# A norm's shift added to the residual rows in the first layer instead of the last conv layer, and weight folding moved beside the first layer

**Profiler page.** How to read it: one execution, slowest core, us unless ns; L and a number is a source line. 1 busy time by engine, 2 the same in 40 slices (tenths; PEclk the granted TensorE clock), 3 DMA queues, 4 the chain that set the end, 5 groups by cost and what they waited for, 6 DMA issues and landing times. The chain is left out here.

```text
span 8096.0 us, 134229 instructions
## 1 busy us (share of the span) xinstructions
PE 5149.8 (64%) x27083; PEld 3716.8 (46%) x27083; DVE 6143.2 (76%) x29320; ACT 4803.3 (59%) x13748; POOL 4914.7 (61%) x4939
## 2 busy tenths in 40 slices
PE   5003333338888768888577777765995667766771
PEld 2002222226666546666355555544554555555551
DVE  9706777738888758888478888885776868888886
ACT  0006878837777647777466666663554646666663
POOL 7767777647777467777275555515764435555553
PEclk8555555569999879999789888987998989898895
DMA  2334555524444334444243333434656733333330
GB/s 88 101 104 104 130 129 131 121 68 150 154 154 156 121 95 160 155 156 161 75 127 130 130 130 130 134 108 134 205 189 227 273 115 115 114 108 108 113 113 32
DMA packets 492515, 1062.21 MB, mean 131 GB/s; under 512 B 230557, under 2 KB 235996, under 8 KB 491734
## 3 DMA queue, kind: packets, MB, share of 16 engines
q1 hardware_dynamic: 340438, 771.87, 29.1%
q0 software_dynamic: 151424, 284.20, 13.3%
HBM read 557.72 MB, written 498.81 MB: 130 GB/s over the span
## 5 line engine op out<-in xcount | busy, mean ns | idle before, releaser
L1526 POOL DMA_INDIRECT xs<-tab,rec x1176 | 1148.6, 977 | 763.5 <-DVE cA L1668 290.4
L1528 POOL DMA_INDIRECT xd<-tab,rec x1176 | 1151.6, 979 | 358.5 <-issue 353.0
L1611 ACT ACTIVATE z<-p_a 128x512 f32<-128x512 f32 x1176 | 697.0, 593 | 544.3 <-PE p_a L1466 534.3
L1605 ACT ACTIVATE st<-xs,cb 128x128 f32<-128x128 f32 x2352 | 804.9, 392 | 223.1 <-DVEq L1717 223.1
L1466 PE MATMUL p_a<-ident,st 128*128 128x128 f32 x2352 | 510.4, 300 | 491.7 <-DVE st L1679 489.4
L1679 DVE SCALAR_TENSOR_TENSOR st<-st,cg 128x128 f32<-128x128 f32 x2352 | 721.7, 348 | 91.9 <-DVE norm L695 61.1
L1557 PE MATMUL p_a<-w_own,xt 128*128 128x256 f32 x2352 | 755.5, 405 | 16.6 <-ACT xt L1596 16.4
L1560 PE MATMUL p_y<-w_qk,xt 128*128 128x258 f32 x2352 | 765.0, 410 | 0.6 <-ACT xt L1596 0.5
L2396 POOL DMA_INDIRECT xs<-res,rec x392 | 425.3, 1085 | 542.0 <-PE p_t L2417 319.7
L1466 PEld LDWEIGHTS p_a<-ident,st 128*128 128x128 f32 x2352 | 285.1, 147 | 842.0 <-DVE st L1679 787.0
L1668 DVE CUSTOM_DVE_ANT_0 junk<-p_y,xs 128x129 f32<-128x129 f32 x2352 | 583.5, 285 | 111.1 <-PE p_y L1560 109.2
(11 more groups left out here) (715 smaller groups left out, 16625.3 us busy)
## 6 DMA issues: line engine op xcount, KB each, us to landing
states<-st SPq DMA_DIRECT2D x168, 910.0 KB
own<-tab SPq DMA_DIRECT2D x168, 448.0 KB
tab<-o SPq DMA_DIRECT2D x168, 448.0 KB
runs<-run SPq DMA_DIRECT2D x112, 448.0 KB, 2.8
tab<-out SPq DMA_DIRECT2D x112, 448.0 KB
x<-tab SPq DMA_DIRECT2D x112, 448.0 KB
angles<-st SPq DMA_DIRECT2D x56, 532.0 KB, 2.8
xsrc<-got SPq DMA_DIRECT2D x56, 448.0 KB
```

The source lines that it names most:

```text
L1526: pool.indirect_dma_start(xs[:, i, j, 0:D], None, table, bass.IndirectOffsetOnAxis(ap=rec[:, i, SRC, j : j + 1], axis=0)).then_inc(got_in[ ...
L1528: pool.indirect_dma_start(xd[:, i, j, :], None, table, bass.IndirectOffsetOnAxis(ap=rec[:, i, PLACE, j : j + 1], axis=0)).then_inc(got_in[ ...
L1605: ins = act.activation(state_of(r, j)[:, h, :], xs[:, c.slot(UB), j, 0:D], ACT.Copy, scale=co.b[:, c.slot(2), h, j : j + 1])
L1611: act.activation(z[:, c.slot(RING), j, :], p_a[two(c, j)][:], ACT.Copy).then_inc(st_copied, 1)
```

**Timings so far.**

- measured, median of 3 runs: 8096.43 us (8089.81 to 8097.83)
- profiled execution, its own time: 8097.89 us
- span of the profile: 8096.0 us, mean granted TensorE clock 0.818
- busy: PE, DVE, ACT, POOL: 64%, 76%, 59%, 61% of the span
- 1000 to 1200 us, in the `gcn` loop (us busy of 200): PE 65.70, DVE 155.66, ACT 161.66, POOL 153.19, granted clock 0.52
- 4900 to 5000 us, in the last `conv` loop (us busy of 100): PE 71.81, DVE 88.97, ACT 68.72, POOL 55.10, granted clock 0.91
- 2800 to 2900 us, end of the first `conv`, fold, start of the second: PE 28.25, DVE 18.53, ACT 7.70, POOL 29.05
- 500 to 540 us, end of `setup`: only POOL is busy

**Reference program.**

```python
x = _layernorm(x + _L0_gnn_ref(...))   # GCN conv, layer norm with gamma and beta, relu
x = _layernorm(x + _L1_gnn_ref(...))   # ln_in, then 3 x (two-head transformer conv, elu, layer norm ln_g[l], ln_b[l])
x = _layernorm(x + _L2_gnn_ref(...))   # SAGE conv, batch norm
x = _layernorm(x + _L3_gnn_ref(...))   # eight-head attention with a gate, layer norm, relu, residual

# _L1_gnn_ref
x = _layer_norm(x, ln_in_g, ln_in_b)
for l in range(3):
    h = _transformer_conv(x, src, tgt, edge_attr, Wq[l], bq[l], Wk[l], bk[l], Wv[l], bv[l], We[l], Wskip[l], bskip[l])
    h = jax.nn.elu(h)
    x = _layer_norm(x + h, ln_g[l], ln_b[l])
```

**Change tried.** The folding of all three conv layers, the turning of the SAGE weights and the preparation of the gate weights of the last layer become one object, `Prepare`, that runs on PE and DVE ahead of their walks in the `gcn` block. Its raw inputs are loaded by SP within `setup`. Its results go to DRAM, and each later phase loads them at its start. The bias split of the first layer moves to the end of DVE's work in `setup`. `gcn` gets a DVE stage `shift` at lag -3, which adds `ln_b` of the last conv norm to the rows of `k.res`; `finished` is now counted by it; the add of `ln_b` in the last `conv` goes. All scratch of `Prepare` lies in rings of the `gcn` block.

```diff
@@ setup: SP, in chunk t=0, u=7; DVE, at its end
+                            for tile, ap in k.raw.loads:
+                                sp.dma_start(tile, ap).then_inc(raw_in, 16)
...
+                dve.wait_ge(raw_in, 16 * len(k.raw.loads))
+                split_in_three(step, dve, k.b_skip, bias_rest, bias_parts, k.b_rows[:, 0, :], k.ident)
@@ Flow.run
                     run_stages(sp, sp_stages, t, u)
+                    if sp_after and isinstance(t, int) and t == 0 and u in sp_after:
+                        sp_after[u](sp)
...
+                if pe_begin:
+                    pe_begin(pe)
                 walk(k, pe, one, LEAD, DRAIN)
@@ new: class Prepare
+    def tensor(self, pe):
...
+        pe.wait_ge(self.rows_in, 16 * 5 * k.L)
+        products(0)                     # the same matmuls as L1371 to L1389, in one of two sets of banks
+        for l in range(k.L):
+            if l + 1 < k.L:
+                products(l + 1)
+            fold(l)                     # the two matmuls of L1393
+        pe.wait_ge(self.freed, k.L)
+        for i in range(2):
+            ins = pe.transpose(self.sets[1][0][:, i * D : (i + 1) * D], k.raw.sage[:, i, :], k.ident[:])
+        ins.then_inc(self.turned, 1)
+        pe.wait_ge(self.prepared, 1)
+    def vector(self, dve):
...
+        self.gates(dve, step)           # the DVE operations of L2328 to L2347
+        for l in range(k.L):
+            dve.wait_ge(self.made, l + 1)
...
+            dve.wait_ge(self.folded, l + 1)
+            step(dve.tensor_copy(w[:, 0 : 2 * X1], p_y[:, 0 : 2 * X1]))
+            dve.nop().then_inc(self.freed, 1)
...
+    def put_away(self, sp):
+        sp.wait_ge(self.prepared, 1)
+        for table, tile in pairs:       # ten transfers to DRAM
+            sp.dma_start(table, tile).then_inc(self.saved, 16)
+        sp.wait_ge(self.saved, 16 * len(pairs))
@@ gcn
-        load_rows(k, [(k.w_skip[:], A["L0_gnn_W"]), ...])
-        split_bias(k)
...
+        def shift(dve, step, c):
+            v = R(n.o[0], c)
+            dve.wait_ge(second.applied2, c.count(1, 1))
+            step(dve.tensor_tensor(v, v, every(k.raw.last_shift), ALU.add))
+            dve.nop().then_inc(shifted, 1)
...
         def begin(dve):
+            side.vector(dve)
...
-        n.finished = second.applied2
+        n.finished = shifted
...
-              [(3, edges), (0, stats), (-1, residual), (0, first.root), (-1, second.root)],
+              [(3, edges), (0, stats), (-3, shift), (-1, residual), (0, first.root), (-1, second.root)],
...
+              pe_begin=side.tensor, sp_after={-4: side.bring, UB - 1: side.put_away})
@@ conv
+                for tile, ap in w_loads:     # folded weights from DRAM, ahead of SP's walk
+                    sp.dma_start(tile, ap).then_inc(w_in, 16)
...
+                pe.wait_ge(w_in, 16 * len(w_loads))
                 walk(k, pe, one, SCORE + 1, 1)
...
                                 affine(dve.tensor_tensor(v4, v4, every(k.ln_g), ALU.mult))
-                            if j == 1:
-                                affine(dve.tensor_tensor(v4, v4, every(k.ln_b), ALU.add))
@@ sage, angle: the blocks that load and prepare weights go; SP loads the prepared weights ahead of its walk
@@ build
-            fold_conv(k, l)
-            k.end_phase()
-            conv(k, src, dst, final)
+            conv(k, l, src, dst)
```

More of the change, by code:

```diff
@@ L361, in one @@
                 def one(t, u):
+                    if isinstance(t, int) and t == 0 and u == UB - 1:
+                        with nc.allow_non_contiguous_dma(reason="columns of gains"):
+                            for tile, ap in k.raw.loads:
+                                sp.dma_start(tile, ap).then_inc(raw_in, 16)
                     ch = Chunk(k, t, u, EAHEAD)
@@ L606, in _ @@
                 dve.nop().then_inc(made, 1)
+                dve.wait_ge(raw_in, 16 * len(k.raw.loads))
+                split_in_three(step, dve, k.b_skip, bias_rest, bias_parts, k.b_rows[:, 0, :], k.ident)
+                for r in range(1, GROUPS[0][1]):
+                    step(dve.tensor_copy(k.b_rows[:, r, :], k.b_rows[:, 0, :]))
             @b.tensor
@@ L975, in _ @@
                 walk(k, dve, one, LEAD, DRAIN)
[L978 to L1006, removed]
 class RowNorm:
@@ L1028, in root, with __init__ @@
         pool.tensor_tensor(self.mv[:, 1:2], self.mv[:, 1:2], self.k.root[:], ALU.pow).then_inc(self.rooted, 1)
+X1 = D + 1
+KEPT = 2 * D + 4
+H_A, W_A = 8, 16
+V_A = W_A + 1
+KEPT_A = H_A * V_A + 16
+QKV = 2 * D + H_A * V_A
+class Raw:
+    def __init__(self, k, c):
+        A = k.a
+        sb = lambda n, s, d=F32: c.enter_context(k.nc.sbuf_tensor(k.name(n), s, d))
+        bc = lambda n: A[n].partition_broadcast(P)
+        self.loads = [(k.w_skip[:], A["L0_gnn_W"]), (k.b_skip[:], A["L0_gnn_b"].partition_broadcast(3)),
+                      (k.ln_g[:], bc("L0_gnn_ln_gamma")), (k.ln_b[:], bc("L0_gnn_ln_beta"))]
+        self.conv = []
+        for l in range(k.L):
+            w, columns = sb("raw_w", [P, 7 * D]), sb("raw_columns", [P, 2])
+            self.conv.append((w, columns))
+            for i, n in enumerate(("Wq", "Wk", "Wv")):
+                self.loads.append((w[:, 2 * i * D : 2 * (i + 1) * D], A["L1_gnn_" + n][l]))
+            self.loads.append((w[:, 6 * D : 7 * D], A["L1_gnn_Wskip"][l]))
+            for i, (first, n) in enumerate((("L1_gnn_ln_in_g", "L1_gnn_ln_g"), ("L1_gnn_ln_in_b", "L1_gnn_ln_b"))):
+                self.loads.append((columns[:, i : i + 1], (A[first] if l == 0 else A[n][l - 1]).unsqueeze(1)))
+        self.last_shift = sb("raw_shift", [P, D])
+        self.loads.append((self.last_shift[:], A["L1_gnn_ln_b"][k.L - 1].partition_broadcast(P)))
+        self.sage, self.sage_b = sb("raw_sage", [P, 2, D]), sb("raw_sage_b", [3, D])
+        self.loads += [(self.sage[:, 0, :], A["L2_gnn_W_l"]), (self.sage[:, 1, :], A["L2_gnn_W_r"]),
+                       (self.sage_b[:], A["L2_gnn_b_l"].partition_broadcast(3))]
+        self.angle = sb("raw_angle", [P, ANGLE_W])
+        self.angle_v, self.angle_gate = sb("raw_angle_v", [P, 2, D]), sb("raw_angle_gate", [P, 3, D])
+        self.angle_b = sb("raw_angle_b", [3, 4, D])
+        kv, ee, q, own = angle_parts(self.angle)
+        self.loads += [(kv[:, 0:D], A["L3_gnn_Wk"]), (ee[:, 0:D], A["L3_gnn_We"]), (q, A["L3_gnn_Wq"]), (own[:, 0:D], A["L3_gnn_Wskip"]),
+                       (self.angle_v[:, 0, :], A["L3_gnn_Wv"]), (self.angle_v[:, 1, :], A["L3_gnn_We"])]
+        for i, n in enumerate(("bq", "bk", "bv", "bskip")):
+            self.loads.append((self.angle_b[:, i, :], A["L3_gnn_" + n].partition_broadcast(3)))
+        for i in range(3):
+            self.loads.append((self.angle_gate[:, i, :],
+                               A["L3_gnn_Wbeta"][i * D : (i + 1) * D, :].rearrange("d o -> (d o)").partition_broadcast(P)))
@@ new lines, with angle_parts, __init__, scratch @@
+ANGLE_W = 2 * (D + H_A * V_A) + 2 * D + 1
+def angle_parts(t):
+    n = D + H_A * V_A
+    return t[:, 0:n], t[:, n : 2 * n], t[:, 2 * n : 2 * n + D], t[:, 2 * n + D : ANGLE_W]
+class Prepare:
+    def __init__(self, k, c, banks, rooms):
+        flats, used = [t[:].rearrange("p r j d -> p (r j d)") for t in rooms], [0] * len(rooms)
+        def scratch(i, s):
+            n = math.prod(s[1:])
+            used[i] += n
+            t = flats[i][0 : s[0], used[i] - n : used[i]]
+            return t.rearrange("p (a b) -> p a b", a=s[1]) if len(s) == 3 else t
+        sb = lambda n, s, d=F32: c.enter_context(k.nc.sbuf_tensor(k.name(n), s, d))
+        sem = lambda n: k.semaphore(n)
+        self.k = k
+        banks = banks + [c.enter_context(k.nc.psum_tensor(k.name(f"fold{i}"), [P, 512], F32)) for i in range(4)]
+        self.sets = [banks[0:4], banks[4:8]]
+        L = k.L
+        self.only, self.spread, self.minus = scratch(0, [P, L, P]), scratch(0, [P, L, P]), scratch(0, [1, D])
+        self.qt, self.kt, self.tmp = scratch(0, [P, 2, D]), scratch(0, [P, 2, X1]), scratch(0, [P, D])
+        self.b3, self.rest, self.parts = scratch(1, [3, D]), scratch(1, [3, D]), scratch(1, [3, 3, D])
+        self.rows = [scratch(2, [1, 9 * D]) for l in range(L)]
+        self.rows_in = sem("rows_in")
+        self.full, self.rest_a, self.parts_a = scratch(1, [3, QKV]), scratch(1, [3, QKV]), scratch(1, [3, 3, QKV])
+        self.w, self.b = sb("folded", [P, L, CONV_W]), sb("folded_b", [3, L, D], BF16)
+        self.sage, self.sage_b = sb("sage_w", [P, 2 * D]), sb("sage_b", [3, GROUPS[0][1], D], BF16)
+        self.angle_b = sb("angle_b", [3, QKV + D + 1], BF16)
+        self.spreads, self.made, self.copied, self.folded, self.freed = [sem(n) for n in ("spreads", "fmade", "fcopied", "ffolded", "ffreed")]
+        self.turned, self.done, self.prepared, self.saved = [sem(n) for n in ("fturned", "fdone", "prepared", "saved")]
+    def tensor(self, pe):
+        k = self.k
+        first = k.ident[0:1, :]
+        hd = lambda h: slice(h * D, (h + 1) * D)
```

(171 more changed lines are left out.)

105 lines of the change are left out of this document (29 added, 76 removed).

**After the run.** Change in run time: +2.4%.

The kernel with the change takes 8290.7 us (median; 8285.5 to 8297.7) against 8097.1 us for the kernel before in the same comparison: ratio 1.024, interval 1.0228 to 1.0251. It is slower by 194 us, where about +50 us was forecast and 8200 us was the end of the range.

The account below looks back on a forecast made before the run. The first layer's loop, POOL's before, was taken to be bound by a ring over two chunks through the record load. Terms -135 - 50 + 20 + 215 = +50 us gave 8145 us, range 7935 to 8200 us.

Parts of the forecast that it names:

- The direction: Whole kernel: +50 us in sum; chances faster 0.31, same 0.11, slower 0.58.
- this term: First layer's loop: record about 8 us too late, 22 us a chunk instead of 17.85, +215 us over some 52 chunks.
- The ring: First layer's loop: record there after 25 us, gathers and landing 19 us, 44 us for two chunks.
- The add itself fits in DVE's slack: First layer's loop, POOL's at 17.85 us a chunk: the add's 1.09 us fits in DVE's slack.
- The last conv loses 56 adds of 1.09 us: Last conv loop, DVE's (89% busy): the adds of 1.09 us go, counted as 50 us off.
- the folding ahead of the loop: First layer: three sets of products take some 60 us, POOL has about 53 us of gathers to issue; 20 us counted.
- The phases that went: Three folds, about 10 us each ahead of first layer and SAGE, 25 us ahead of last layer: 135 us off.
- The folds themselves: Fold phases: each holds 30 us, from 2836.4 to 2866.6 us in one; there are three.
- The other side: First layer's loop stays near 17.85 us as ACT and DVE rearrange; about 7935 us; faster given 0.31.

**Why the prediction was wrong in size and right in direction.**

**The main cause.** The change lets the new add of the shift, which stands behind the edge sums and the statistics of newer chunks in DVE's iteration, give SP leave to load the index record of a chunk eight further on. The record then lands after POOL needs it. The first layer's loop was POOL's, with 14 gathers a chunk issued without a stop and 17.85 us from chunk to chunk. It became a ring over two chunks: gathers, landing, ACT's weighing and second apply, DVE's roots, edge sums and statistics, the add, the load of the record, gathers. It grew from 981.6 to 1329.3 us, and POOL stood idle for the record for 245 of 900 us in it, where before no wait for it was longer than 0.3 us. With the loads waiting for ACT's apply again, and the add left where it is, the loop took 1015.2 us and the kernel 7974.0 us instead of 8290.7. With the add cut to one of 128 columns but the order kept, the loop still took 1289.8 us. With the whole add kept as the releaser but put first in DVE's iteration, it took 1037.9 us. So the order of the release costs 314 us and the work of the add itself at most some 40.

**The direction and the mechanism were read rightly from the trace of the kernel before.** The prediction compared when SP issued the record (1006.02 us), when the gathers needed it (1013.19) and when the statistics ahead of the new add end (1017.56), and found the record 8 us late. The kernel after shows add, load, landing and gathers in just this order.

**The step that failed is the size of this term: +215 us predicted, +348 us measured.** Two parts of it were mis-sized.

- The ring was put at 25 + 19 = 44 us for two chunks. Over eight distances it was that, 45 us. In most others it was 51 us, with chunks 18.2 and 33 us apart by turns. The 19 us for gathers and landing, read off an undisturbed chunk, were 25.4 us there: POOL, once late, issues two chunks back to back, and the end of the first chunk's gathers lands beside the transfers that SP has just been given leave for. The prediction took one steady pitch and didn't ask whether a ring over two chunks must share its time evenly. Storing 448 KB more in this burst lengthened the delay of the last gathers by 0.8 us, loading 384 KB less shortened it by 0.4 us, and the pair took 52.0 and 51.0 us instead of 51.2. In proportion the whole burst of 1.79 MB would make 2 to 3 of the 6 us, an estimate from these two single runs; the rest stays open.
- "The add itself fits in DVE's slack" was wrong by 34 us: with the release put right the loop still took 1015.2 us against 981.6. The chain of ACT and DVE ran at 16.8 us a chunk before, when it had to catch up, and POOL at 18.2, so there were 1.4 us of slack. The chain needed them: every eighth chunk took 21 us, and two chunks of 16.8 us made up for it. The add takes 1.09 us and 0.33 us of waiting before it, the whole of the slack. With it no chunk in the stretch listed took under 18.2 us, and with the add cut to one column the short distance was 17.2 us. What the eighth chunk loses is no longer made up. A mean pitch hid this slack and its use.

**The terms that were right, or nearly.** The last conv loses 56 adds of 1.09 us: 50 us predicted, 59.1 measured, nearly all of 56 x 1.09 = 61. With the shift moved and the folding left in its old place that loop gave back only 37.9 us, so how close 59.1 comes to 61 isn't shown to be the adds' doing alone. Outside these two loops the prediction had -135 + 20 = -115 us, and the trace shows 195.1 - 347.7 + 59.1 = -93.5 us. The start of the first layer, in detail: its block begins 9 us earlier, its first add of `ln_b` comes 12.9 us later, so the folding ahead of the loop cost 22 us, against 20 predicted. The phases that went are then worth about 116 us and not 135. The folds themselves were read rightly: from a conv's last row write by POOL to the first gather of the next conv it was 36.0 us before, twice, and is 7.5 and 8.8 us after, so they gave 28.5 and 27.2 us of the 30 counted. But between the first conv's first gather and the third's only 41.1 us came back, because the second conv itself, from its first gather to its last row write, took 14 us longer (1116.9 against 1102.9 us). The prediction held the rest of the kernel fixed. Why the second conv is longer stays open: with the shift alone moved it took 1110.2 us.

**What the sum would have been.** With the measured 348, 59 and 93.5 us it is +195 us. Of the 145 us between +50 and +195, 133 lie in the one loop.

**The other side.** The strongest way to a faster kernel was named as a loop that stays near 17.85 us, with 7935 us. Nothing in the kernel as changed did that; but with one wait changed it came to 7974.0 us, 39 us off that figure, and the first layer's loop is 34 us longer there than before.

**What to carry to other kernels.**

When an operation is put behind the last step of a pipelined stage, ask what that step releases, not only what the operation costs: here 1.09 us a chunk on an engine with 1.4 us to spare turned into 5.7 us a chunk through a semaphore that also freed input slots. Count input slots free where their readers are done, not behind the new step, and let only the store wait for that one; with that the same change gained 1.5% instead of losing 2.4%. When a ring is closed over several chunks, take its sum as a lower bound: the chunks need not share it evenly, and bunched work meets other transfers.

**What the hardware showed that was not expected.**

A loop limited by a ring of two chunks ran in two gaits within one execution, 22.5 us a chunk evenly and 18.2 with 33 us by turns, and fell from the first into the second after a chunk that took 25.7 us. The same even spell, and a limp before and after it, came with the weights folded in their old place.

Gathers issued by POOL made little headway beside SP's transfers: 68 packets in 6 us while SP's queue held 98.4% of the DMA engines' time, against 340 in the 8 us before. The Trainium skill, "DMA: Bandwidth & Descriptors", section "Queues, rings and completion order", says that each DMA engine takes turns between the queues it has work for, a packet at a time. An even share of turns isn't what these 6 us look like; the packets of the two queues differ in size and nothing here shows how they were lined up, so the runs don't decide it. The last gathers of such a chunk landed 6.9 us after POOL had issued them, 1.6 us in the even gait, and changing SP's 1.79 MB by +448 or -384 KB moved this by +0.8 and -0.4 us.
